# Cross-attention by pairs of heads on the two halves of TensorE's rows

**Profile.** How to read it: one execution, slowest core, us unless ns; L and a number is a source line. 1 busy time by engine, 2 the same in 40 slices (tenths; PEclk the granted TensorE clock), 3 DMA queues, 4 the chain that set the end, 5 groups by cost and what they waited for, 6 DMA issues and landing times. The chain is left out here.

```text
span 711.4 us, 13311 instructions
## 1 busy us (share of the span) xinstructions
PE 602.2 (85%) x3580; PEld 492.3 (69%) x3580; DVE 587.9 (83%) x1282; ACT 454.6 (64%) x1094; POOL 227.9 (32%) x435
## 2 busy tenths in 40 slices
PE   2979889988999999899999336899997689797996
PEld 2757778767887778778787325666666577575885
DVE  4768899878898788998889747899983599979995
ACT  3657777766777677767777125888883356344563
POOL 1553334323333333333335354722132321414000
PEclk9989999999999999999999868999998699998999
DMA  8020000000000000000000002000000220200000
GB/s 255 17 54 2 2 29 3 1 1 0 0 30 0 1 0 0 0 0 1 1 1 1 1 4 82 1 1 0 0 0 1 78 77 2 77 1 0 0 0 29
DMA packets 15342, 13.48 MB, mean 19 GB/s; under 512 B 1984, under 2 KB 14656, under 8 KB 15296
## 3 DMA queue, kind: packets, MB, share of 16 engines
q1 hardware_dynamic: 15072, 12.94, 6.2%
q10 hardware_dynamic: 224, 0.03, 0.0%
HBM read 12.44 MB, written 0.52 MB: 18 GB/s over the span
## 5 line engine op out<-in xcount | busy, mean ns | idle before, releaser
L516 ACT ACTIVATE p_raw<-bank,bias 128x512 f32<-128x512 f32 x128 | 87.7, 688 | 43.1 <-DVE bias L587 39.4
L582 DVE TENSOR_REDUCE neg_max<-bank 128x1 f32<-128x512 f32 x128 | 86.9, 679 | 5.9 <-issue 4.0
L657 POOL TENSOR_SCALAR p_norm<-p_raw,rinv 128x512 f32<-128x512 f32 x128 | 87.0, 692 | 0.1
L606 DVE TENSOR_TENSOR pT_lo<-bank,pT_hi 128x512 fp32r<-128x512 f32 x128 | 82.4, 685 | 3.9 <-issue 2.3
L534 ACT ACTIVATE pT_hi<-bank 128x512 fp32r<-128x512 f32 x128 | 69.7, 599 | 24.9 <-PE bank L439 23.4
L1472 ACT ACTIVATE act_hi<-act_f 128x512 fp32r<-128x512 f32 x56 | 35.4, 632 | 58.9 <-DVE act_f L1515 58.8
L439 PE MATMUL bank<-ident,p_norm 128*128 128x128 f32 x512 | 66.8, 273 | 0.4 <-DVE pT_lo L606 0.4
L439 PEld LDWEIGHTS bank<-ident,p_norm 128*128 128x128 f32 x512 | 59.8, 141 | 9.3 <-issue 1.2
L451 PE MATMUL bank<-pT_hi,vals 128*128 128x256 f32 x256 | 64.9, 286 | 1.5 <-DVE o_lo L598 1.5
L451 PE MATMUL bank<-pT_lo,vals 128*128 128x256 f32 x256 | 64.0, 283 | 0.0
L426 PE MATMUL bank<-keys,q_hi 128*128 128x512 f32 x128 | 54.7, 427 | 3.0 <-ACT p_raw L516 2.8
(11 more groups left out here) (272 smaller groups left out, 1731.3 us busy)
## 6 DMA issues: line engine op xcount, KB each, us to landing
ctx_raw<-in_ctx SPq DMA_DIRECT2D x4, 512.0 KB, 4.7
wkv_raw<-in_L_xattn_Wkv SPq DMA_DIRECT2D x2, 1024.0 KB, 11.1
gu_raw<-in_L_ffn_w_gate SPq DMA_DIRECT2D x4, 448.0 KB, 3.6
gu_raw<-in_L_ffn_w_up SPq DMA_DIRECT2D x4, 448.0 KB, 4.3
dn_raw<-in_L_ffn_w_down SPq DMA_DIRECT2D x4, 448.0 KB, 5.1
wout_raw<-in_L_xattn_Wout SPq DMA_DIRECT2D x2, 512.0 KB, 14.8
x<-in_x SPq DMA_DIRECT2D x1, 512.0 KB, 6.8
wq_raw<-in_L_xattn_Wq SPq DMA_DIRECT2D x1, 512.0 KB, 10.2
```

The costliest lines, as they stand in the source:

```text
L516: act.activation(p_raw[:, h % 2, t, :], s_bank[t][:, :], ACT.Exp, bias=bias[:, h % H, t:t + 1], scale=X_SCALE, accum_out=row_sum[:, h % H, ...
L582: dve.tensor_reduce(neg_max[:, h % H, t:t + 1], s_bank[t][:, :], AX_X, ALU.max, negate=True).then_inc(max_s, 1)
L606: dve.tensor_tensor(pT_lo[:, h % 2, 2 * half:2 * half + 2, :], t_bank[half][:, :].rearrange("p (j n) -> p j n", j=2), f(pT_hi[:, h % 2, 2 ...
L657: pool.tensor_scalar(p_norm[:, h % 2, t, :], p_raw[:, h % 2, t, :], rinv[:, h % H, t:t + 1], 1.0, ALU.mult, ALU.mult).then_inc(p_norm_s, 1)
```

**Timings so far.**

| | before |
|---|---|
| time, median of 3 runs | 719.25 us (715.19 to 719.41) |
| span of the profiled execution | 711.4 us |
| PE busy | 602.2 us (85%) |
| DVE busy | 587.9 us (83%) |
| ACT busy | 454.6 us (64%) |
| POOL busy | 227.9 us (32%) |
| first and last score matmul start | 37.9 and 385.2 us |
| last `yT` copy of the cross-attention starts | 397.7 us |

**Computes.**

```python
q = split_heads(layernorm(x) @ Wq) * DH ** -0.5          # B, H=16, N=256, DH=64
k, v = split(ctx @ Wkv)                                  # B, H, M=512, DH, from 256 channels
k = concat(nk, k); v = concat(nv, v)                     # null key and value first
out = softmax(q @ k.T) @ v                               # all float32
out = merge_heads(out) @ Wout                            # N x 1024 times 1024 x 128
x = x + layernorm(out) * ln_scale + ln_bias
x = x + self_attention_and_experts(x)
```

**Modification.** Two heads make a step. Queries of both are projected by three matmuls onto 128 rows, one head on each half. Keys are kept as `keys_hi` and `keys_lo` for the two heads; three products for each head run on 64 rows, the two heads in turn. The two halves of an output are copied by ACT and added by DVE, two heads lie on the two halves of the rows, POOL splits them, and one projection of 128 rows serves both. The projection runs for four pairs at once, twice per batch. Values are copied by ACT and split by POOL. Keys, values, queries and context transposes share one bank, scores have four. Exponentials and normalised probabilities share one buffer. All batches are written out; no loops are left in the cross-attention.

```diff
-UNITS = [("c", 0), ("c", 1), ("k", 0), ("v", 0, 0), ..., ("k", 7)]
+HP = H // 2
+NP = B * HP
...
+FIRST = [("c", 0, 0), ("c", 1, 0), ("k", 0, 0), ("k", 1, 0), ("k", 2, 0),
+         ("v", 0, 0), ("v", 0, 1), ("v", 0, 2), ("v", 0, 3), ("k", 3, 0)]
...
-        act.activation(k.keys[0:DH, 2 * i, :], src[0:DH, :], ACT.Copy)
-        last = act.activation(k.keys[DH:P, 2 * i + 1, :], src[DH:P, :], ACT.Copy)
+        last = act.activation(k.keys_hi[:, i, :], src[:, :], ACT.Copy)
...
-        dve.tensor_tensor(k.keys[DH:P, h, :], src[0:DH, :], f(k.keys[0:DH, h, :]), ALU.subtract)
-        last = dve.tensor_tensor(k.keys[0:DH, h + 1, :], src[DH:P, :], f(k.keys[DH:P, h + 1, :]), ALU.subtract)
+        last = dve.tensor_tensor(k.keys_lo[:, i, :], src[:, :], f(k.keys_hi[:, i, :]), ALU.subtract)
...
-            act.activation(k.wq_hi[:, :, :, :], twice(wq_raw[:, :, :]), ACT.Copy).then_inc(wq_hi_s, 1)
+            act.activation(k.wq_hi[:, :, :], wq_raw[:, :, :], ACT.Copy).then_inc(wq_hi_s, 1)
...
-            for h in range(H):
-                last = pe.matmul(pU[:, :], nv_diag[:, h, :], wout_raw[0:DH, h, :], start=h == 0, stop=h == H - 1)
+            for p in range(HP):
+                last = pe.matmul(pU[:, :], nv_diag[:, p, :], wout_raw[:, p, :], start=p == 0, stop=p == HP - 1)
...
+        s_bank, t_bank, unit_bank, out_bank = banks[0:4], banks[4:6], banks[6], banks[7]
+        o_part, y_part = out_bank[:, 0:N], out_bank[:, N:2 * N]
...
+            def scores(g, t):          # PE
+                G = 2 * g + t
+                if t == 0:
+                    pe.wait_ge(q_lo_s, g + 1)
+                    if g >= AHEAD:
+                        pe.wait_ge(k_lo_s, g - AHEAD + 1)
+                if G >= 2:
+                    pe.wait_ge(p_exp, 2 * G - 2)
+                for m, (q, keys) in enumerate(((q_hi, k.keys_hi), (q_lo, k.keys_hi), (q_hi, k.keys_lo))):
+                    for i in range(2):
+                        last = pe.matmul(score_bank(G, i)[:, :], q[rows(i), g % 2, t * P:(t + 1) * P], keys[rows(i), g % HP, :],
+                                         start=m == 0, stop=m == 2)
+                        if m == 2:
+                            last.then_inc(s_ps, 1)
...
+            def project_out(s):        # PE, every fourth step, for four pairs
+                pe.wait_ge(o_lo_s, QUART * (m + 1))
...
+                for j in range(QUART):
+                    g = QUART * m + j
+                    for n, (w, x) in enumerate(((k.wout_hi, o_hi), (k.wout_hi, o_lo), (k.wout_lo, o_hi))):
+                        last = pe.matmul(y_part, w[:, g % HP, :], x[:, g % O_KEPT, :], start=j == 0 and n == 0,
+                                         stop=m % 2 == 0 and j == QUART - 1 and n == 2)
...
+            for s in STEPS:            # PE
+                transpose_probs(s - 1, 1, 1)
+                if not after_context(s):
+                    keys_unit(s)
+                scores(s + 1, 1)
+                transpose_probs(s, 0, 0)
+                transpose_probs(s, 0, 1)
+                project_out(s)
+                if after_context(s):
+                    keys_unit(s)
+                    weighted_values(s - 1, 1)
+                    values_unit(s)
+                else:
+                    values_unit(s)
+                    weighted_values(s - 1, 1)
+                transpose_probs(s, 1, 0)
+                project_q(s + 2)
+                null_probs(s)
+                context_unit(s, 0)
+                weighted_values(s, 0)
+                scores(s + 2, 0)
+                context_unit(s, 1)
...
+            def values_copy(g):        # ACT
+                act.activation(v_raw[:, g % 2, :], unit_bank[:, :], ACT.Copy).then_inc(v_raw_s, 1)
+            def o_copy(g, i):          # ACT
+                act.activation(o_raw[:, g % 2, i, :], o_part, ACT.Copy).then_inc(o_raw_s, 1)
...
+            def o_halves(g, i):        # DVE
+                dve.tensor_tensor(o_sum[rows(i), g % 2, :], o_raw[0:DH, g % 2, i, :], o_raw[DH:P, g % 2, i, :], ALU.add).then_inc(o_sum_s, 1)
+            for s in STEPS:            # DVE
+                probs_tail(s - 1, 1, 1)
+                if not after_context(s):
+                    keys_tail(s)
+                maximum(s + 1, 1, 0)
+                maximum(s + 1, 1, 1)
+                probs_tail(s, 0, 0)
+                shift(s + 1, 1)
+                probs_tail(s, 0, 1)
...
+                o_halves(s - 1, 0)
+                o_halves(s - 1, 1)
+                q_tail(s + 2)
...
+                inverse_sum(s + 1, 0)
+                probs_tail(s, 1, 0)
+                maximum(s + 2, 0, 0)
+                maximum(s + 2, 0, 1)
+                inverse_sum(s + 1, 1)
+                shift(s + 2, 0)
...
+            def values_split(g):       # POOL
+                pool.tensor_scalar(values_of(k, i, t, 0), raw, 1.0, 1.0, ALU.mult, ALU.mult).then_inc(v_hi_s, 1)
+                pool.wait_ge(v_hi_s, g + 1)
+                pool.tensor_tensor(values_of(k, i, t, 1), raw, f(values_of(k, i, t, 0)), ALU.subtract).then_inc(v_lo_s, 1)
+            def o_split(g):            # POOL
+                pool.tensor_scalar(o_hi[:, g % O_KEPT, :], o_sum[:, g % 2, :], 1.0, 1.0, ALU.mult, ALU.mult).then_inc(o_hi_s, 1)
+                pool.wait_ge(o_hi_s, g + 1)
+                pool.tensor_tensor(o_lo[:, g % O_KEPT, :], o_sum[:, g % 2, :], f(o_hi[:, g % O_KEPT, :]), ALU.subtract).then_inc(o_lo_s, 1)
+            for s in STEPS:            # POOL
+                whole_sum(s, 1)
+                normalise(s, 1, 0)
+                normalise(s, 1, 1)
+                normalise(s, 0, 1)
+                null_gap(s + 1, 0)
+                null_weight(s, 0)
+                o_split(s - 2)
+                null_weight(s, 1)
+                whole_sum(s + 1, 0)
+                null_gap(s + 1, 1)
+                values_split(s)
+                normalise(s + 1, 0, 0)
```

More of the change, by code:

```diff
@@ L69, in token_stats, with project @@
     last.then_inc(done, 1)
[L74 to L82, removed]
-    if kind == "c":
[L84 to L89, removed]
+HP = H // 2
+NP = B * HP
+def project(pe, k, kind, i, t, out):
+    if kind == "c":
+        for tile in range(KT):
+            last = pe.transpose(out[:, tile * P:(tile + 1) * P], k.ctx_raw[:, tile, i * P:(i + 1) * P], k.ident[:, :])
+        return last
     n = 0
@@ L252, in _ @@
                 .then_inc(wk_lo_s, 1)
-            dve.wait_ge(null_in, 32)
+            dve.wait_ge(null_in, 48)
             dve.wait_ge(diag_zero, 1)
-            diagonal = nv_diag[:, :, :].rearrange("p a b -> p (a b)")[:, 0:H * H:H + 1]
-            dve.tensor_copy(diagonal, nv_col[:, :].broadcast_to([DH, H])).then_inc(diag_set, 1)
+            for i in range(2):
+                half = slice(i * DH, (i + 1) * DH)
+                diagonal = nv_diag[half, :, :].rearrange("p a b -> p (a b)")[:, i:HP * H:H + 2]
+                last = dve.tensor_copy(diagonal, nv_col[half, :].broadcast_to([DH, HP]))
+            last.then_inc(diag_set, 1)
             dve.wait_ge(wq_in, 16)
@@ L271, in _ @@
             dve.tensor_scalar(k.s0n[:, :, :], pS0[:, :, :], -X_SCALE, None, ALU.mult)
-            for n in range(CT + 3, len(FIRST_UNITS)):
-                projected_tails(dve, k, *first(n))
+            for n in range(CT + 3, len(FIRST)):
+                first_tails(dve, k, *first(n))
             dve.wait_ge(u_hi_s, 1)
@@ L349, in cross_attention @@
[L349 to L363, removed]
+        o_ps, o_raw_s, o_sum_s, o_hi_s, o_lo_s = sem("o_ps"), sem("o_raw_s"), sem("o_sum_s"), sem("o_hi_s"), sem("o_lo_s")
@@ new lines, in cross_attention, with unit_at @@
+        p0_ps, p0_hi_s, p0_lo_s, y_ps, y_first, y_whole = (
+            sem(n) for n in ("p0_ps", "p0_hi_s", "p0_lo_s", "y_ps", "y_first", "y_whole"))
+        c_ps, c_hi_s, c_lo_s = sem("c_ps"), sem("c_hi_s"), sem("c_lo_s")
+        k_ps, k_hi_s, k_lo_s = sem("k_ps"), sem("k_hi_s"), sem("k_lo_s")
+        v_ps, v_raw_s, v_hi_s, v_lo_s = sem("v_ps"), sem("v_raw_s"), sem("v_hi_s"), sem("v_lo_s")
+        AHEAD = HP // 2
+        QUART = 4
+        STEPS = range(-2, NP + 3)
+        def unit_at(g):
+            n = g + AHEAD
+            return n if g >= 0 and n < NP else None
@@ new lines, in context_at, with after_context, projected_at, nulls_at @@
+        def context_at(g):
+            return g // HP + 1 if g >= 0 and g % HP == AHEAD - 1 and g // HP + 1 < B else None
+        def after_context(g):
+            return g >= 1 and context_at(g - 1) is not None
+        def projected_at(g):
+            m = (g - 2) // QUART - 1
+            return m if (g - 2) % QUART == 0 and 0 <= m < NP // QUART else None
+        def nulls_at(g):
+            return g // HP - 1 if g > HP and g % HP == 1 else None
+        def score_bank(G, i):
+            return s_bank[(2 * G + i) % 4]
@@ L365, in cross_attention, with rows, columns, token_tile @@
+        def rows(i):
+            return slice(i * DH, (i + 1) * DH)
+        def columns(g):
```

(190 more changed lines are left out.)

452 lines of the change are left out of this document (219 added, 233 removed).

**Predicted.** TensorE was taken to bound the loop: 43 us saved over 32 pairs, some 3 us from weight preparation, about 2 us lost in the tail, so 719 - 44 = 675 us, range 655 to 703 us.

**Outcome.** Faster: a run takes 5.2% less time than it did.

| | before | after |
|---|---|---|
| time, median | 718.63 us (4 runs) | 680.31 us (679.54 to 682.24, 4 runs) |
| span of the profiled execution | 711.4 us | 678.9 us |
| PE busy | 602.2 us (85%) | 580.8 us (86%) |
| DVE busy | 587.9 us (83%) | 512.8 us (76%) |
| ACT busy | 454.6 us (64%) | 423.3 us (62%) |

The ratio of after to before over the fast runs is 0.9477 (95% interval 0.9444 to 0.9510): 38 us less. The profiled execution of before is one of its quick ones, so the two spans differ by only 32.5 us.

What follows compares the result with a forecast made beforehand.

Steps and rivals of the forecast that it cites:

- this overlap: Cross-attention scores: 64-row matmuls on the two row halves overlap, so 12 count as 6 slots, 1.4 us a pair.
- the bound of the loop: Cross-attention loop: TensorE bounds it, at 10.4 us a pair before and 9.2 us after the change.
- The halved projections: Query and output projections: three matmuls of 256 columns each instead of six, 0.7 us a pair less on TensorE.
- step time: Cross-attention loop: a pair of heads takes 10.0 us instead of 11.35, with waits kept near 0.8 us.
- as 6 slots, 1.4 us: Cross-attention scores on TensorE: 12 matmuls of 64 rows a pair cost 1.4 us, against 1.9 us for 8 before.
- the relief of VectorE: Cross-attention: VectorE loses key, value and query subtractions and some small ones, falling from 9.9 to about 8.0 us a pair.
- The shorter preparation of the weights: Weight preparation: being shorter, it gives some 3 us.
- The longer tail: Last projection of the cross-attention: its longer tail takes about 2 us back.
- the 43 forecast for the loop: Cross-attention loop: steps of 10.0 us instead of 11.35 over 32 pairs give 43 us.

**Why the prediction was right, and which of its terms were off.**

The main cause of the gain is that score matmuls of two heads, on the two halves of TensorE's rows, run at the same time. With the matmuls of both heads of a pair put on the same rows, all else alike, the kernel took 722.1 us instead of 680.3: 42 us, more than the whole gain of 38, and 1.1% more than the kernel before took beside it. The prediction inferred this overlap from a self-attention row where four matmuls took 0.51 us instead of 0.64, and counted twelve half-row matmuls of 512 columns as six slots. The trace shows it: six of them, in three simultaneous pairs, take 0.91 us, and 1.59 us on the same rows. The Trainium skill, page "TensorEngine Tiling (Array Packing)", section "Key Properties", has different tiles execute matmuls in parallel; by the 0.68 us between these two figures the traces agree.

The prediction took TensorE as the bound of the loop. That held for what is added to it: with the query and output projections run twice, which makes them as many matmuls as before the change, the kernel took 703.0 us, 22.7 us more, or 0.71 us a pair for 0.7 us of work. The halved projections are the second large term of the gain.

Its step time was right, 10.0 us a pair forecast and measured, but made of other parts. It put TensorE at 9.2 us a pair and left 0.8 us of waits; busy time came to 9.6 us with 0.4 us idle. That the two errors cancel is luck. The term that was too small is the twelve half-row matmuls "as 6 slots, 1.4 us": the change between 128-row and 64-row matmuls comes on top. Where nothing was waited for, the starts into a score group, inside it and out of it are 0.32, 0.34 and 0.33 us apart instead of 0.23. With three full-row matmuls in the place of the six, TensorE was busy for the 9.2 us a pair of the forecast, a step of a batch that also projects the next one's keys and values fell from 10.06 to 9.66 us, and the kernel took 668.7 us, 11.6 less. So the change of row form costs about 0.4 us a pair. The same section of the Trainium skill says that a change of tiling mode drains TensorE, which these gaps agree with.

The prediction treated the relief of VectorE, from 9.9 to about 8.0 us a pair (7.5 measured), as work that had only to fit. That was too simple. With only the subtraction of the values taken back from GpSimd to VectorE, at 0.71 us a pair, the kernel took 693.9 us, 13.6 more; with the values' head and subtraction done by ScalarE and VectorE straight from the bank it took 699.1 us. With the subtraction alone VectorE was busy for 125.0 of 160 us, 8.1 us of a step of 10.4. At that load it still delays TensorE where its order is fixed: TensorE did the same work a pair and was idle for 5.1 us more in 160, of which 3.2 us ended with results of VectorE, 2.6 of them with the query's remainder (`q_lo`), which VectorE computed behind the values in that run. So about a third of the gain needs the move to GpSimd, though GpSimd takes 1.29 us for what VectorE does in 0.69. The sizes of these runs (42, 23, 14 and more) don't add up to the gain: each takes away one part with the others in place. What the four score banks, the unrolled batches and the shared buffer of exponentials and probabilities add was not tried.

The two small terms were both too favourable. The shorter preparation of the weights was to give 3 us; the first score matmul starts at 37.0 instead of 37.9 us, so it gave 0.9. The longer tail was to take 2 us. Windows from the first matmul of the last score group to the end of the cross-attention, before and after (us, then busy time of PE, PEld, DVE, ACT, POOL, granted clock):

```profile
385.20:398.10 12.90, 10.73 (x78) 9.28 (x78) 8.34 (x20) 7.13 (x19) 3.65 (x9) 1.00 0.01 1
```

```profile
338.30:363.20 24.90, 17.64 (x107) 15.27 (x107) 11.79 (x25) 10.77 (x27) 11.12 (x24) 0.86 0.00 1
```

From the last scores to the end it is 24.9 us instead of 12.9. A part is only bookkeeping: scores now run up to two pairs ahead, so more of the work lies behind the last of them. But TensorE is idle for 7.3 of the 24.9 us, against 2.2 of 12.9, and its granted clock averages 0.86 there: from 350.0 to 351.7 us it is 0.50, the lower of the two levels (1.2 GHz), after TensorE had stood idle for 2.3 us up to 348.6 us. Waits there, 338 to 364 us (us in total, times, longest):

```profile
POOL o_hi L837 <- DVE o_sum L743: 5.2, 2, 3.6
...
DVE yT L759 <- PE bank L533: 4.2, 1, 4.2
...
PEld bank L493 <- POOL attn_probs L809: 3.5, 2, 2.5
```

They are on the chain through the inverse sum, GpSimd's normalising and the transposes, and on the last pair's way through ScalarE's copy, VectorE's addition, GpSimd's split and a burst of twelve projection matmuls. How the 12 us divide between bookkeeping and these waits was not tried. From first to last score matmul the time fell by 46.0 us (347.3 to 301.3), a little over the 43 forecast for the loop, but part of that is the same bookkeeping; the rest of the kernel behind the cross-attention is 2.4 us longer in these two profiles. Together: 46.0 - 12.0 - 2.4 + 0.9 = 32.5 us, the difference of the two spans.

**What to carry to other kernels.**

Where a contraction has only 64 rows, two independent ones on the two halves of TensorE's rows cost little more than the time of one (0.91 us for six matmuls, 1.59 on the same rows): look in any trace of the kernel for neighbours on different rows to see whether they overlap, and count slots, not matmuls. Add the cost of changing the row form for each group, and so make groups long and few. When the bound engine gets lighter, an engine busy for nearly four fifths of the step (8.1 of 10.4 us here) is not free: what its fixed order puts ahead of a value that the bound engine waits for is paid.

**What the runs showed of the hardware.**

The order of matmuls on different row halves hardly matters within a short group. With all three products of one head ahead of the three of the other in the program, the six still took 0.90 us, the recorded starts stayed pairwise together and the kernel took 680.2 us. The Trainium skill, page "TensorE: Matmul & The Clock Gate", section "Part 3: Packing small matmuls — row/col tiling", says that matmuls start and end strictly in program order. These records do not agree, since the second head's first product starts with the first head's first, ahead of two products that stand before it; the measurement decides here, for groups of three behind three.

Between 128-row matmuls of 512 columns and 64-row ones three starts were 0.32, 0.34 and 0.33 us apart, with no operand to wait for; with full rows in the same place all were 0.23 us apart. In a first group of scores, where the weights wait for the query's remainder, two gaps of that size stood with full rows too (0.25 us after a matmul of 256 columns, then 0.33 us), so gaps alone don't show a change of form.
